# A fused tokenizer, attention and mixture-of-experts block: the first batch's first pass inside the attention, and operand transfers on three queues instead of one

## The diff under test

Of the twelve operand transfers of a batch, the two of the low third go to POOL's queue with a semaphore of their own, right after POOL has made that third. The maxima's rows are issued by ScalarE, after it has copied the maxima and the values. For batch 0 the residuals, the first pass, its maxima and their turn and transfer are placed in the last steps of the first attention and right behind it, ahead of the projection of the tails. `pass1`, `row_max` and `split_max` are moved up in the file, with no change but the wait on the new semaphore.

```diff
+SOFT_PARTS = (2,)
+SOFT_SENDS = 2 * sum(part in SOFT_PARTS for part in Q_PART)
+SENDS = 2 * PAIRS - SOFT_SENDS
-SENDS = 2 * PAIRS
...
 # SyncE
             def send_rest(b):
                 send_part(b, 1, s_mid)
-                send_part(b, 2, s_low)
-
-            def send_m(b):
-                p = b % BUFS
-                sp.wait_ge(s_mev, b + 1)
-                sp.dma_start(qstack[b % STACKS][ROWS:ROWS + PARTS], mpartsT[:]).then_inc(m_in[b % STACKS], 16)
...
-                if s < B:
-                    send_m(s)
...
 # POOL
+            def send_soft(b):
+                p = b % BUFS
+                if b >= STACKS:
+                    pool.wait_ge(s_p2, NH * (b - STACKS + 1))
+                pool.wait_ge(s_low, b + 1)
+                for i in range(PAIRS):
+                    rows = slice(i * HD, (i + 1) * HD)
+                    if Q_PART[i] in SOFT_PARTS:
+                        pool.dma_start(qstack[b % STACKS][rows], parts[p][:, Q_PART[i], 0:HALF]).then_inc(soft_in[b % STACKS], 16)
+                    if K_PART[i] in SOFT_PARTS:
+                        pool.dma_start(kstack[b % STACKS][rows], parts[p][0:P:2, K_PART[i], HALF:PCOLS]).then_inc(soft_in[b % STACKS], 16)
...
                 if s in (9, 10, 11):
                     low(s - 9)
+                    send_soft(s - 9)
...
                 if BUFS <= s + 2 < B:
                     low(s + 2)
+                    send_soft(s + 2)
...
 # ScalarE
+            def send_m(b):
+                act.wait_ge(s_mev, b + 1)
+                act.dma_start(qstack[b % STACKS][ROWS:ROWS + PARTS], mpartsT[:]).then_inc(m_in[b % STACKS], 16)
...
+                if 0 < s < B:
+                    m_out(s)
                 if s < B:
-                    m_out(s)
                     values_out(s)
+                if 0 < s < B:
+                    send_m(s)
...
+            m_out(0)
+            send_m(0)
             split_tails()
...
 # VectorE, in the attention's steps
+                if s == 9:
+                    take_residuals()
+                if s == 11:
+                    row_max(0, 0)
                 if s == 8:
                     first_tails()
+            row_max(0, 1)
+            row_max(0, 2)
+            split_max(0)
...
-            for k in range(P1):
-                row_max(0, k)
-            split_max(0)
...
 # TensorE, in the attention's steps
+                if s == 11:
+                    pass1(0, 1)
+                    pass1(0, 2)
                 if 0 <= s - 4 < GROUPS:
                     heads_of(s - 4, min(s, GROUPS))
...
+                if s == 9:
+                    residuals()
                 if s in (7, 8, 9):
                     project(s - 7)
                 if s == 10:
-                    residuals()
+                    pass1(0, 0)
...
-                if s < B:
+                if 0 < s < B:
                     turn_max(s)
...
-            pe.wait_ge(s_rest, BUFS)
-            pass1(0, 0)
-            pe.wait_ge(s_resid, 2)
-            pass1(0, 1)
-            pass1(0, 2)
+            turn_max(0)
             pe.wait_ge(s_hlc, GROUPS)
             project_tails()
```

More of the change, by code:

```diff
@@ L490, in fusion_kernel @@
         stack_in = [sem(f"s_stack_in{i}") for i in range(STACKS)]
+        soft_in = [sem(f"s_soft_in{i}") for i in range(STACKS)]
         m_in = [sem(f"s_m_in{i}") for i in range(STACKS)]
@@ L887, in high @@
                     act.wait_ge(stack_in[(b - BUFS) % STACKS], 16 * SENDS * rounds(b - BUFS))
+                    act.wait_ge(soft_in[(b - BUFS) % STACKS], 16 * SOFT_SENDS * rounds(b - BUFS))
                 act.activation(parts[b % BUFS][:, 0, :], proj_bank(b)[:, 0:PCOLS], ACT.Copy).then_inc(s_high, 1)
@@ L1280, in first_tails, with take_residuals, row_max, split_max @@
                 dve.tensor_copy(sx_rep[:], tails[:, 0:NH, :].unsqueeze(2).broadcast_to([P, NH, B, TAIL])).then_inc(s_rep, 1)
+            def take_residuals():
+                dve.wait_ge(s_res_mm, 1)
+                dve.tensor_copy(resid[:], banks[1][:, 0:2 * D].rearrange("p (k d) -> p k d", k=2)).then_inc(s_resid, 2)
+            def row_max(b, k):
+                dve.wait_ge(s_p1, b * P1 + k + 1)
+                if k == 0 and b > 0:
+                    dve.wait_ge(s_m, M4.at(b - 1, "rest"))
+                m = mx[:].rearrange("p (a h) -> p a h", h=2)
+                dst, keys = (m[:, :, 0], LH) if k == 0 else (m[:, (k - 1) * NE:k * NE, 1], MAIN)
+                dve.tensor_reduce(dst, banks[k % 2][:, :].rearrange("p (a t) -> p a t", t=keys),
+                                  axis=AX, op=ALU.max).then_inc(s_p1_free, 1)
+            def split_max(b):
+                dve.wait_ge(s_p1_free, P1 * (b + 1))
+                if b > 0:
+                    dve.wait_ge(s_mT, b)
+                dve.tensor_copy(mparts[:, 0, :], mx[:]).then_inc(s_m, 1)
+                dve.wait_ge(s_m, M4.at(b, "high"))
+                dve.tensor_tensor(mrest[:], mx[:], mparts[:, 0, :], ALU.subtract).then_inc(s_m, 1)
+                dve.wait_ge(s_m, M4.at(b, "rest"))
+                dve.tensor_copy(mparts[:, 1, :], mrest[:]).then_inc(s_m, 1)
+                dve.wait_ge(s_m, M4.at(b, "mid"))
+                dve.tensor_tensor(mparts[:, 2, :], mrest[:], mparts[:, 1, :], ALU.subtract).then_inc(s_m, 1)
             center1(0)
@@ L1726, in tok_v, with pass1 @@
                 mm.then_inc(s_kp, 1)
+            def pass1(b, k):
+                p = b % BUFS
+                if b == 0 and k == 1:
+                    pe.wait_ge(s_resid, 2)
+                if k == 0:
+                    pe.wait_ge(stack_in[b % STACKS], 16 * SENDS * rounds(b))
+                    pe.wait_ge(soft_in[b % STACKS], 16 * SOFT_SENDS * rounds(b))
+                if k == 1 and b > 0:
+                    pe.wait_ge(s_mev, b)
+                if k != 1 and b + k > 0:
+                    pe.wait_ge(s_p1_free, b * P1 + k // 2)
+                bank = banks[k % 2]
+                blocks = range(NH * NE // 2) if k == 0 else range((k - 1) * NE, k * NE)
+                first, keys = (0, LH) if k == 0 else (MAIN, MAIN)
+                mask = mask_rows
+                if k == 0:
+                    mask = mask_rows.rearrange("p (a t) -> p a t", t=MAIN)[:, :, LH:MAIN].unsqueeze(1).broadcast_to([P, 2, NE, LH])
+                pe.matmul(bank[:, :], ident_bf, mask, start=True, stop=False)
+                for i, a in enumerate(blocks):
+                    n, e2 = a // 2, a % 2
+                    cols = slice(e2 * HALF + first, e2 * HALF + first + MAIN)
+                    mm = pe.matmul(bank[:, i * keys:(i + 1) * keys], qstack[b % STACKS][0:ROWS, n, cols],
+                                   kstack[b % STACKS][0:ROWS, n, 0:keys], start=False, stop=(a == blocks[-1]))
+                mm.then_inc(s_p1, 1)
             pe.wait_ge(s_gmc, 2)
@@ L1796, in project_tails @@
                 mm.then_inc(s_tproj, 1)
[L1798 to L1818, removed]
             def pass2(b, n):
```

## The program it belongs to

```python
h = concat([gelu(patches(x) @ weight + bias), txt], axis=1)
h = h + attn(layernorm(h))
h = h + ffn(layernorm(h))

# ffn
sx = einsum('bsh,ndh->bnsd', x, hl_w) + hl_b
q = einsum('bnsd,neod->bneso', sx, wq)
k = einsum('bnsd,nod->bnso', sx, wk)
v = einsum('bnsd,nod->bnso', sx, wv)
scores = einsum('bnesd,bntd->bnest', q, k) * d ** 0.5 + causal
att = softmax(scores, axis=-1)
qkv = einsum('bnest,bntd->bnesd', att, v)
...
```

## Where the time went without the edit

| | us |
|---|---|
| median of 3 runs | 421.82 |
| lowest and highest | 417.39 and 430.81 |
| the profiled execution's own time | 423.67 |
| its span in the trace | 421.9 |
| PE busy | 338.1 (80%) |
| DVE busy | 277.4 (66%) |
| ACT busy | 198.1 (47%) |
| POOL busy | 157.7 (37%) |

### Its profile

How to read it: one execution, slowest core, us unless ns; L and a number is a source line. 1 busy time by engine, 2 the same in 40 slices (tenths; PEclk the granted TensorE clock), 3 DMA queues, 4 the chain that set the end, 5 groups by cost and what they waited for, 6 DMA issues and landing times.

```text
span 421.9 us, 8424 instructions
## 1 busy us (share of the span) xinstructions
PE 338.1 (80%) x2823; PEld 211.2 (50%) x2823; DVE 277.4 (66%) x740; ACT 198.1 (47%) x524; POOL 157.7 (37%) x205
## 2 busy tenths in 40 slices
PE   1678998696987887889889999888799988897350
PEld 1446766473554444554555655545465554554230
DVE  4736777625554573595749689679748967947745
ACT  1242676514444454555544565555536455565220
POOL 4440143408232234215511750551264064163434
PEclk9959999959799999999959999999979999999855
DMA  9530000222332232222222222222222222210001
GB/s 173 110 152 2 2 2 9 62 63 76 73 81 65 71 79 62 58 61 54 56 58 58 65 63 68 54 58 63 64 62 60 62 57 58 59 25 1 14 0 29
DMA packets 59612, 24.13 MB, mean 57 GB/s; under 512 B 33168, under 2 KB 58960, under 8 KB 59568
## 3 DMA queue, kind: packets, MB, share of 16 engines
q1 hardware_dynamic: 56272, 19.92, 20.9%
q10 hardware_dynamic: 2576, 2.59, 2.3%
q0 software_dynamic: 720, 1.08, 1.0%
HBM read 4.59 MB, written 1.08 MB: 13 GB/s over the span
## 4 chain that ended last, share of the span: by engine, by line
PE 37%; SPq 31%; DVE 9%; DMA 7%; issue 5%; ACT 3%; POOL 2%; ACTq 0%; DVEq 0%; POOLq 0%
SPq L569 14%; SPq L567 14%; DMA qstack<-mpartsT 7%; PE bank L1829 5%; PE bank L1856 5%; PE bank L1830 4%; PE bank L1843 2%; SPq L583 2%; PE bank L1784 2%; PE bank L1812 2%; PE bank L1648 1%; PE bank L1816 1%; PE bank L1664 1%; PE bank L1606 1%; PE bank L1936 1%
## 5 line engine op out<-in xcount | busy, mean ns | idle before, releaser
L1345 DVE TENSOR_REDUCE mx<-bank 128x4 f32<-128x512 f32 (+1 forms) x96 | 63.7, 685 | 48.2 <-PE bank L1816 48.2
L965 ACT ACTIVATE o_flat<-bank 128x512 f32<-128x512 f32 x128 | 75.0, 593 | 35.7 <-PE bank L1830 34.4
L657 POOL TENSOR_TENSOR parts<-rest,parts 128x388 bf16<-128x388 f32 x32 | 32.0, 999 | 120.8 <-ACT parts L892 120.8
L1829 PE MATMUL bank<-masks_sb 128*128 128x512 bf16 x128 | 50.6, 395 | 20.6 <-DMA qstack<-mpartsT 20.2
L1830 PE MATMUL bank<-qstack,kstack 99*128 99x512 bf16 x128 | 50.4, 394 | 0.0
L1812 PE MATMUL bank<-masks_sb 128*128 128x512 bf16 x96 | 38.7, 403 | 9.6 <-DMA kstack<-parts 4.7
L888 ACT ACTIVATE parts<-bank 128x388 bf16<-128x388 f32 x32 | 15.8, 495 | 62.4 <-PE bank L1696 62.4
L1816 PEld LDWEIGHTS bank<-kstack,qstack 96*128 96x128 bf16 x512 | 32.2, 101 | 15.7 <-issue 3.5
L1816 PE MATMUL bank<-kstack,qstack 96*128 96x128 bf16 (+1 forms) x512 | 39.2, 211 | 0.0
L1856 PE MATMUL bank<-k,o_flat 128*128 128x84 f32 x256 | 37.4, 292 | 0.0
L1856 PEld LDWEIGHTS bank<-k,o_flat 128*128 128x128 f32 x256 | 35.3, 204 | 2.6
(11 more groups left out here) (311 smaller groups left out, 674.1 us busy)
## 6 DMA issues: line engine op xcount, KB each, us to landing
qstack<-parts SPq DMA_DIRECT2D x192, 64.0 KB, 2.3
kstack<-parts SPq DMA_DIRECT2D x192, 16.5 KB, 1.9
arena<-in_txt SPq DMA_DIRECT2D x4, 256.0 KB, 10.5
h1c<-arena SPq DMA_DIRECT2D x8, 124.0 KB
k<-in_c ACTq DMA_DIRECT2D x1, 922.5 KB, 4.7
out<-arena SPq DMA_DIRECT2D x6, 128.0 KB, 2.2
arena<-in_masks ACTq DMA_DIRECT2D x1, 646.0 KB, 6.0
arena<-in_x SPq DMA_DIRECT2D x1, 512.0 KB, 7.9
```

Of the source, the lines that this page charges most:

```text
L657: pool.tensor_tensor(parts[b % BUFS][:, 2, :], rest[:], parts[b % BUFS][:, 1, :], ALU.subtract).then_inc(s_low, 1)
L965: act.activation(pT[:, n, :], banks[2 + n % 2][:, :], ACT.Exp).then_inc(s_ex, 1)
L1345: dve.tensor_reduce(dst, banks[k % 2][:, :].rearrange("p (a t) -> p a t", t=keys), axis=AX, op=ALU.max).then_inc(s_p1_free, 1)
L1829: pe.matmul(bank[:, :], ident_bf, mask_cols, start=True, stop=False)
```

## A guess before measuring

The prediction took SyncE's issuing of transfers to bound the loop over batches. From 421.8 us it subtracted 14 us for the loop and 3 us ahead of it, giving 405 us, range 393 to 418.

## Timing with the edit

Run time went down by 3.9%.

The change took the kernel from 423.7 us (median of 4 runs, 417.39 to 430.81) to 402.83 us (median of 4, 401.87 to 405.89). The ratio is 0.961 with a 95% interval of 0.949 to 0.974; it leaves out runs more than 1.5% above the fastest of the same kernel, which count as slow, so that before stands in it with 417.39 and 421.82 us. The profiled execution took 403.55 us, its span 401.7 us, 20.2 us less than before.

The account below looks back on a forecast made before the run.

Parts of the forecast that it names:

- What bounded the loop: Loop over 32 batches: SyncE's queue issuing, twelve rows and one maxima transfer, 8.2 us of a batch of about 9 us.
- The size of that term: Loop: TensorE at some 97% busy would give back about 21 us; two thirds taken, 14 us.
- That both moves are needed: Loop: two operand rows and the maxima's rows leave SyncE together, 8.2 to 6.2 us a batch, one gain of 14 us.
- The start of the loop: Ahead of the loop: first pass and maxima, run inside the attention, give back about 3 of 4.4 us.
- The strongest other way: Loop: TensorE's clock, granted 0.83 in most of a denser loop, stretches its work to about 428 us; slower given 0.06.

## Looking back

### Why the prediction was right

The prediction was 405 us, 393 to 418, and the kernel took 402.83 us, against 423.7 us before.

**What bounded the loop: right.** The prediction said that one queue's issuing held the loop. That is the main cause of the outcome. With thirteen transfers per batch on SyncE the loop from batch 1 to 31 took 275.3 us; with twelve, eleven or ten it took 255.2 to 257.0 us; and with three spare transfers per batch put back onto SyncE, whose data nothing reads, the whole changed kernel went to 426.93 us, its loop to 280.5 us. The sum of the queue closes: twelve operand rows at a pitch (from one issue to the next) of 0.64 us and the maxima's rows at 0.8 us are 8.5 us; the attention's rows and the outputs, twelve transfers of about 0.7 us in these thirty steps, are about 0.3 us a batch, and SyncE's own waits, 13 us over the 25 batches between 100 and 330 us, about 0.5 us. That is 9.3 us, and the measured batch is 9.18 us. The prediction's 8.2 us had left the last two out, and said so.

**The size of that term: near, and by luck.** It was put at 14 us, two thirds of the 21 us that TensorE would give back if its idle time in the loop shrank until it was 97% busy. The two queue moves alone gave 14.3 us by the medians (410.21 us, beside 424.51 us for the kernel before in the same comparison, whose single runs leave 6.5 to 17.5 us), and 17.9 us between the kernel with the early first pass alone (420.72 us) and the whole change. But the gain is made up otherwise than the sum says. TensorE's idle time gave back only 9.4 us, from 31.6 to 22.2 us of the loop, so it is 91% busy: the waits for transfers, 24.4 us, went, and waits for exponentials (6.5 and 3.1 us) and maxima (5.6 and 4.6 us) came in their place. As much, 9.7 us, came from its busy time, 243.6 to 234.0 us for the same work, which the sum did not have: in the loop it was granted 0.96 before and 0.99 after. And 4.5 us were lost behind the loop, which the sum did not have either; 9.4 + 9.7 - 4.5 is 14.6 us in this pair of profiles, beside the 5.7 us won ahead of the loop. The kernel with the early first pass alone, thirteen transfers a batch as before, shows the same state of the loop: 274.2 us long, idle for 33.3 us (30 matmuls are missing from its trace), at 0.95.

**That both moves are needed: not so.** The prediction counted the removal of two rows and of the maxima's rows as one gain and did not see that each alone is enough. Moving only the maxima's rows to ScalarE took the kernel to 406.79 us, moving only the low third to POOL to 408.94 us, moving both to 410.21 us. A queue costs only what it exceeds the next bound by: twelve issues, 7.7 us, already fit under the 8.5 us that the rest of the loop needs.

**The start of the loop: the term was too small, 3 us for 4 to 7 us.** With the first pass put back behind the attention the kernel took 410.21 us, with it moved up 402.83 us, 7.4 us less; with only the low third moved off SyncE the same step went from 408.94 to 404.79 us, 4.2 us. The prediction counted only the 4.4 us of the first pass itself. It missed that the residuals move up with it, 3.7 us of matmuls (at the lower clock) that stood between the attention's last groups. It also missed TensorE's clock there: in the trace of before, between 85 and 91 us, the granted clock is 0.50, its lower level of 1.2 GHz, after a stretch from 79 to 82 us in which TensorE was busy for 0.94 of 3 us; with the residuals and the first pass moved into these stretches, it is 1.00 throughout, the upper level. The same stretches of three kernels (columns: stretch, us, PE busy us, granted clock, DMA share, GB/s), first before:

```profile
79.00:82.00 3.00, 0.94 (x6) 1.00 0.26 61
82.00:85.00 3.00, 2.07 (x6) 0.66 0.26 60
85.00:88.00 3.00, 3.00 (x15) 0.50 0.23 55
88.00:91.00 3.00, 2.53 (x9) 0.50 0.31 73
```

then with the whole change:

```profile
79.00:82.00 3.00, 1.69 (x13) 1.00 0.32 75
82.00:85.00 3.00, 1.97 (x16) 1.00 0.37 90
85.00:88.00 3.00, 2.14 (x19) 1.00 0.35 83
88.00:91.00 3.00, 2.05 (x24) 1.00 0.33 78
```

and with only the queue moves:

```profile
82.00:85.00 3.00, 2.54 (x8) 0.50 0.34 85
85.00:88.00 3.00, 3.00 (x16) 0.50 0.38 89
88.00:91.00 3.00, 2.53 (x7) 0.50 0.29 68
```

How the gain divides between moved work and clock was not measured, and the clock did not stay up in every kernel with the early start: with that start alone it was granted 0.50 from 95 to 104 us instead. On a queue that is still full the early start is worth little: alone it took the kernel to 420.72 us, inside the range of before (416.66 to 427.70), because the maxima of batch 1 were then turned 10.8 us after those of batch 0, where the whole change needs 7.7 us.

**The strongest other way, that a denser loop would be granted a lower clock: it did not happen.** The mean granted clock rose from 0.918 to 0.940. In the trace of before, two of the three falls in the loop come right behind a wait for the maxima's rows: TensorE stands still for 1.58 us until 212.31, and between 214 and 222 us it is granted 0.50; it stands still for 2.33 us until 303.69, and is granted 0.50 from 306 to 310 us. The changed kernel has no such wait, and in its loop only one fall, around 98 to 101 us. That such a wait brings the fall is not shown: nine other waits of over 1.2 us for these rows, one of 1.62 us, had none behind them. What the falls cost is seen in the rows: in the profiled run of before, the batch that holds the first of these falls took 11.89 us and the next 10.27 us, against 8.84 us just ahead of them, and TensorE's busy time in the whole loop, at a granted clock of 0.96 against 0.99, was 9.7 us longer than after.

**Not in the sum: the end.** Of the 4.5 us lost behind the loop, 2.95 us fall behind VectorE's last instruction, where SyncE waits for TensorE's sequencer for 3.2 us. That wait stands in all five profiles in which POOL issues transfers in the loop and is 0.2 us in the three others, one of which declares four unused semaphores. It goes with POOL's transfers; by what mechanism stays open. The other 1.6 us go with a stretch of 3.4 us at the lower clock (0.50) behind the turn of the last maxima; the three kernels with both the maxima's rows on ScalarE and the low third on POOL show it, the five others do not, and why is open.

### What to carry to other kernels

Count the issues on a queue per step and multiply them by their pitch; if the sum is near the step's time, one issue less can be worth as much as three less, so take off the cheapest one first and stop when another engine sets the pace. Here the maxima's rows moved to ScalarE bring the loop's whole gain, without POOL's transfers and their 2.95 us at the end; that move together with the early first pass was not tried. Idle time is not all that a full queue can cost: here half of what the loop gained was TensorE's busy time, at a higher granted clock. Starting an engine's work earlier pays only if the queue that feeds the next step can follow, and work moved into an idle stretch of TensorE can, as here between 79 and 91 us, go with a higher clock there.

### What the runs showed of the hardware

- An issue of operand rows on SyncE holds its queue for about 0.64 us, for the 64 KB of the query rows as for the 16.5 KB of the key rows; they land 2.3 and 1.9 us after the issue. The Trainium skill, "DMA: Bandwidth & Descriptors", section "Issuing engines are not separate DMA queues", says that issuing from several engines saves only the sequencer's time to start the transfers, usually small against the transfer. The trace agrees with the first half: landing stayed at 2.3 us for the query rows. The second half does not hold for their sum here: thirteen such small times were the loop's bound.
- POOL paid 0.58 and 0.51 us of its own busy time for the two issues, 35 us over 32 batches (its busy time went from 157.7 to 191.1 us), and their rows landed in 2.3 us each, against 2.3 and 1.9 us for the same shapes from SyncE:

```profile
qstack<-parts SPq DMA_DIRECT2D x160, 64.0 KB, 2.3
kstack<-parts SPq DMA_DIRECT2D x160, 16.5 KB, 1.9
qstack<-parts POOLq DMA_DIRECT2D x32, 64.0 KB, 2.3
...
kstack<-parts POOLq DMA_DIRECT2D x32, 16.5 KB, 2.3
```

The Trainium skill, "DMA: Bandwidth & Descriptors", section "Specifications", gives about 1 us to the first byte from POOL and about 0.6 us from SyncE. The key rows agree with that difference of 0.4 us (2.3 against 1.9 us to landing), the query rows do not show it (2.3 us from either).
